# Value-bias differences kept on 8 partitions of SBUF, and the spread loads that read them there

### Which function is being tuned?

```python
def _cross_attention(q_in, kv_in, wq, bq, wk, bk, wv, bv, wo, bo, bias_k, bias_v):
    qh = (q_in @ wq + bq).reshape(b, q_len, H, K)
    kh = (kv_in @ wk + bk).reshape(b, t, H, K)
    vh = (kv_in @ wv + bv).reshape(b, t, H, K)
    kh = jnp.concatenate([kh, jnp.broadcast_to(bias_k, (b, 1, H, K))], axis=1)
    vh = jnp.concatenate([vh, jnp.broadcast_to(bias_v, (b, 1, H, K))], axis=1)
    logits = jnp.einsum('bqhk,bthk->bhqt', qh, kh) / scale
    weights = jax.nn.softmax(logits, axis=-1)
    ctx = jnp.einsum('bhqt,bthk->bqhk', weights, vh).reshape(b, q_len, H * K)
    return ctx @ wo + bo
...
x = res + _cross_attention(h, xf_1, ...)      # layer 1
x = res + _cross_attention(h, xf_2, ...)      # layer 2, the same context here
h = jax.nn.gelu(h @ w_fc1 + b_fc1, approximate=False) @ w_fc2 + b_fc2
```

### Which lines change?

The DRAM tile, the write to it and its semaphore are gone. The first spread waits for the subtraction itself, after the first two loads of value weights and the first of key weights have been issued. Each spread reads its row from the partition of `beta_s` that holds it, with a step of zero over the 128 copies.

```diff
--- before.py
+++ after.py
@@ -178,7 +178,6 @@
         woH, woL = sb("woH", [P, 2, QUAD, HID], F32R), sb("woL", [P, 2, QUAD, HID], F32R)
         bv_s, beta_s = sb("bv_s", [QUADS, 2, QW]), sb("beta_s", [QUADS, QW])
         beta = sb("beta", [P, 2, QW])
-        beta_rows = nc.dram_tensor("beta_rows", (QUADS, QW), F32).ap()
         kb_d = sb("kb_d", [P, LAYERS * HEADS])
         kb_s = sb("kb_s", [P, LAYERS * HEADS])
         kbH, kbL = sb("kbH", [P, LAYERS * HEADS], F32R), sb("kbL", [P, LAYERS * HEADS], F32R)
@@ -221,7 +220,7 @@
             sem("d_" + n) for n in ("ct", "mask", "x", "rows", "w1", "w2", "out")]
 
         d_wv, d_wk, d_wq, d_beta = [[sem(f"d_{n}{i}") for i in range(2)] for n in ("wv", "wk", "wq", "beta")]
-        d_bv, d_rows_out = sem("d_bv"), sem("d_rows_out")
+        d_bv = sem("d_bv")
         d_wo = [sem(f"d_wo{h}") for h in range(2)]
 
         c_hi, c_lo = sem("c_hi"), sem("c_lo")
@@ -323,10 +322,9 @@
                 if n >= 2:
                     sp.wait_ge(v_add, TT * (n - 2) + TT)
                 if n == 0:
-                    sp.wait_ge(d_rows_out, 16)
-                src = beta_rows[n]
-                sp.dma_start(beta[:, n % 2, :], bass.AP(tensor=src.tensor, offset=src.offset,
-                                                        ap=[[0, P], [1, QW]])).then_inc(d_beta[n % 2], 16)
+                    sp.wait_ge(beta_done, 1)
+                src = beta_s[n:n + 1, :].unsqueeze(1).to_broadcast([1, P, QW])
+                sp.dma_start(beta[:, n % 2, :], src).then_inc(d_beta[n % 2], 16)
 
             def load_wq(n):
                 if n >= 2:
@@ -359,8 +357,6 @@
             sp.dma_start(mask8[:, :], mask_rows).then_inc(d_mask, 16)
             sp.dma_start(flat(w0v_s[:, :, :]), w0v).then_inc(d_w0v, 16)
             sp.dma_start(flat(ct_raw[:, :, :]), ctx_t).then_inc(d_ct, 16)
-            sp.wait_ge(beta_done, 1)
-            sp.dma_start(beta_rows, beta_s[:, :]).then_inc(d_rows_out, 16)
             load_wv(0)
             load_wk(0)
             load_wv(1)
```

### What did one profiled run look like?

The page is one execution under the profiler, slowest core; times in us unless marked ns, Lnnn a source line. Parts: engine busy times, 40 slices in busy tenths (PEclk is TensorE's granted clock), DMA queues, the critical chain, the costliest instruction groups (busy, mean ns, idle before and its releaser), DMA issues.

```text
span 152.9 us, 3298 instructions; the slowest of 8 cores (148.1 to 152.9 us)
## 1 busy us (share of the span) xinstructions
PE 143.2 (94%) x1088; PEld 129.4 (85%) x1088; DVE 104.6 (68%) x328; ACT 101.3 (66%) x275; POOL 73.0 (48%) x78
## 2 busy tenths in 40 slices
PE   7788599999999999999979999999999999999992
PEld 7665368877778999999969989999999999979992
DVE  2448355876857569878298893757998998853471
ACT  3534655799778669879776767565979667636550
POOL 3404654389536009847595990001977966300000
PEclk9999758999999999999999999999999999999999
DMA  5889999999999237999894794003939322000000
GB/s 91 199 233 277 147 227 197 220 160 329 302 135 289 112 88 228 122 287 106 279 330 154 169 317 174 32 4 83 396 66 239 117 69 69 4 0 0 4 0 34
DMA packets 9265, 24.04 MB, mean 157 GB/s; under 512 B 1168, under 2 KB 2064, under 8 KB 8992
## 3 DMA queue, kind: packets, MB, share of 16 engines
q1 hardware_dynamic: 9248, 23.82, 61.0%
HBM read 23.67 MB, written 0.15 MB: 156 GB/s over the span
## 4 chain that ended last, share of the span: by engine, by line
PE 52%; DMA 22%; DVE 6%; ACT 5%; issue 5%; SPq 4%; POOL 3%; ACTq 0%; DVEq 0%
DMA wv_raw<-wv 11%; PE ring L434 6%; DMA wo_raw<-wo 6%; PE a_ps L586 6%; PE ring L268 6%; PE ring L270 6%; PE ring L269 6%; PE pt_ps L495 4%; ACT pr L719 4%; DVE pr L868 3%; DMA beta_rows<-beta_s 3%; DMA bv_s<-bv_rows 2%; PE ring L668 2%; PE o_ps L268 2%; PE o_ps L270 2%
## 5 line engine op out<-in xcount | busy, mean ns | idle before, releaser
L1086 POOL TENSOR_TENSOR woL<-wo_raw,woH 128x512 fp32r<-128x512 f32 x15 | 19.3, 1283 | 28.4 <-DVE woH L908 28.4
L1078 POOL TENSOR_TENSOR wvL<-wv_raw,wvH 128x512 fp32r<-128x512 f32 x15 | 19.9, 1335 | 13.3 <-ACT wvH L710 13.3
L1078 POOL TENSOR_TENSOR wkL<-wk_raw,wkH 128x512 fp32r<-128x512 f32 x16 | 20.7, 1308 | 7.2 <-ACT wkH L710 7.1
L868 DVE TENSOR_SCALAR_CACHE_REDUCE pr<-pr,rs 128x256 f32<-128x256 f32 x48 | 21.1, 477 | 0.8
L268 PE MATMUL ring<-ctxH,wkH 128*128 128x256 f32 x64 | 19.0, 297 | 0.0
L719 ACT ACTIVATE pr<-sc,nb 128x257 f32<-128x257 f32 x32 | 14.9, 476 | 4.4 <-DVE nb L861 4.2
L495 PE MATMUL pt_ps<-ident,pr 128*128 128x128 f32 x96 | 15.7, 288 | 2.3 <-DVE pr L868 2.1
L270 PE MATMUL ring<-ctxH,wkL 128*128 128x256 f32 x64 | 17.8, 279 | 0.0
L269 PE MATMUL ring<-ctxL,wkH 128*128 128x256 f32 x64 | 17.8, 279 | 0.0
L727 ACT ACTIVATE pt<-pt_ps 128x512 f32<-128x512 f32 x24 | 14.2, 592 | 5.0 <-PE pt_ps L495 4.9
L434 PE MATMUL ring<-hT,wq_raw 128*128 128x128 f32 x128 | 16.9, 275 | 0.0
(11 more groups left out here) (123 smaller groups left out, 375.7 us busy)
## 6 DMA issues: line engine op xcount, KB each, us to landing
wv_raw<-wv SPq DMA_DIRECT2D x8, 512.0 KB, 8.0
wk_raw<-wk SPq DMA_DIRECT2D x8, 512.0 KB, 8.2
wq_raw<-wq SPq DMA_DIRECT2D x8, 512.0 KB, 6.9
wo_raw<-wo SPq DMA_DIRECT2D x16, 256.0 KB, 5.3
beta<-beta_rows SPq DMA_DIRECT2D x8, 256.0 KB, 8.1
w_s<-w SPq DMA_DIRECT2D x2, 1024.0 KB, 9.7
w0o_s<-w0o SPq DMA_DIRECT2D x1, 512.0 KB, 12.6
rows_b<-out_rows SPq DMA_DIRECT2D x1, 384.0 KB, 14.0
```

Source lines behind the costliest of these rows:

```text
L868: t = dve.tensor_scalar(pr[:, s % 2, h, 0:SEQ], pr[:, s % 2, h, 0:SEQ], rs[:, s % 2, h:h + 1], None, ALU.mult, ALU.add, accum_out=told[:, ...
L1078: pool.tensor_tensor(half(flat(lo[:, n % WSLOTS]), h), half(raw[:, n % 2, :], h), as_f32(half(flat(hi[:, n % WSLOTS]), h)), ALU.subtract). ...
L1086: pool.tensor_tensor(half(flat(woL[:, n % 2]), h), half(wo_raw[:, :], h), as_f32(half(flat(woH[:, n % 2]), h)), ALU.subtract).then_inc(wo_ ...
```

### How fast was the old version?

| what | value |
|---|---|
| median of 3 runs | 154.75 us |
| profiled execution, its own time | 154.69 us |
| its span, slowest core | 152.9 us |
| spans of the 8 cores | 148.1 to 152.9 us |
| TensorE busy | 143.2 us (94%) |
| VectorE, ScalarE, GpSimd busy | 104.6, 101.3, 73.0 us |
| HBM read | 23.67 MB |
| spread loads | x8, 256 KB each, median 8.1 us from issue to landing |

### What was predicted before the run?

Loads bound the first part, then TensorE with loads close behind. Eight spreads at 7.5 us add 60 us of DMA time; partly hidden, with faster later loads and 3.8 us given back, 18 us remain: 154.75 + 18 = 173 us, range 151.5 to 190.

### What happened to the run time?

The kernel now needs 15.7% more time.

The changed kernel takes 179.87 us (median of 4 runs, 179.25 to 182.11), against 154.93 us for the kernel before, run beside it. The ratio is 1.1575, with a 95% interval of 1.1486 to 1.1665: 24.9 us slower. One of the four runs, that of 182.11 us, was in a slower state, and the ratio leaves it out. The profiled span is 177.4 us (core 6); the spans of the eight cores lie between 173.6 and 177.4 us, so every core pays.

What follows compares the result with a forecast made beforehand.

Steps and rivals of the forecast that it cites:

- The rate of one partition: Source of the spreads: one partition gives no more than one of sixteen DMA engines, 26 GB/s, so a spread takes 10 us.
- The extra time of a spread: Each of eight spreads: 10 us from one partition against about 2.2 us before, some 7.5 us more.
- The earlier start: Load-bound head: without the DRAM trip the first spread and all behind it start 3.83 us sooner, giving at most 3.8 us.
- how much of the added DMA time costs time: Whole kernel: of 60 us added DMA time, some 18 us remain after idle time, faster later loads and 3.8 us given back.
- 26 us of idle DMA time: Between 8 and 119 us, mostly 42 to 60 and 75 to 110 us: idle DMA time to hide part of the spreads.
- the loads behind: DMA queue: loads behind each slow spread are held up; no separate size given.

### Why the direction was right and the amount too small

**The main cause.** A spread load copies one 2 KB row to all 128 partitions of SBUF. The kernel went from 154.93 to 179.87 us because each of the eight spread loads now reads its row 128 times from one partition of SBUF. While one ran alone, the sixteen DMA engines were over 80% busy and moved 28 GB/s, so that 262 KB take 9.4 us, and every load behind it in the one queue was held up. With the order and waits of the changed kernel but the rows read from an input in DRAM, the kernel took 153.1 us. With one row from each of the 128 partitions of SBUF, the first spread issued at 11.6 in place of 7.5 us, it took 153.23 us. With sixteen source partitions, each read eight times, it took 153.61 us. So neither the new order nor SBUF as a source nor rereading costs the time; reading one partition does.

**The rate of one partition: right.** The forecast took one partition to give what one of sixteen DMA engines carries in a wide load, 414 / 16 = 26 GB/s, and so 10 us a spread. Measured were 28 GB/s, and 11.1 to 11.2 us from issue to landing for the quickest of each core. Less the 9.4 us of moving, an estimated 1.7 us is fixed. The Trainium skill, "SBUF — State Buffer", section "Door 1: The DMA port swizzle", states 27.6 GB/s measured for partitions 0 to 3. The trace agrees.

**It looks like a path of neighbours rather than a partition.** With sixteen neighbouring source partitions, the shortest landing was 4.3 us; with sixteen standing eight apart it was 3.0 us on the slowest core. Less the same 1.7 us this is an estimated 2.6 and 1.3 us, against 9.4 us for one: shares of about 1/4 and 1/7. If each partition had its own limit of 28 GB/s, both would have moved at up to 16 x 28 = 448 GB/s, in 0.6 us. The same section of the Trainium skill puts partitions 0 to 15 on 4 of 16 ports, and its formula gives 8 ports for every eighth partition. The landings agree with both.

**The extra time of a spread: near for one that runs alone, too large for the others.** The forecast had 7.5 us: 10 us for the new spread less 2.2 us for the old one, which is 7.8. The 2.2 us came from a rate of 121 GB/s in one microsecond of the old kernel, when the load of query weights issued 0.5 us after the spread could be moving too. As means over the eight cores the seventh spread, with a quiet queue, took 4.4 us to land before and 11.2 us after, 6.8 us more. The third to sixth and the last took 2.5 to 4.7 us more, as the old spreads themselves had needed 6.4 to 9.7 us there.

**The earlier start: it gave next to nothing.** The forecast allowed it 3.8 us at most, and 1.7 us for the loads of weights ahead of the first spread, which are three and not two. With DRAM rows in the new order the first spread was issued 3.95 us earlier (mean of the eight cores), but the fourth load of value weights at 26.8 us against 26.7 before: the lead was gone. That kernel is 155.28 - 153.1 = 2.2 us faster than the one before, yet its lead in the issues appears only after 73 us, and the kernel that reads 128 own rows, whose first spread starts no earlier than before the change, is as fast.

**The step that failed: how much of the added DMA time costs time.** The forecast charged eight times 7.5, 60 us of DMA time, and kept 18 us of it, for a time of 173 us. Its own terms, 26 us of idle DMA time and 3.8 us given back, leave 30 us; nothing in the trace stood behind the step from 30 to 18. Measured, the packets of the queue took 117.1 us in place of 93.3, 23.8 us more and not 60, and the kernel took 24.9 us more. So the charge was too large, and so was the part taken as hidden. The two errors worked against each other, and that 173 us came as near as it did is in part luck. Three things were missed in what stays hidden.

First, the place. Over the kernel with rows from the input in DRAM the change costs 179.87 - 153.1 = 26.8 us. With one-partition reads in the first three spreads alone the kernel took 159.5 us, so 20.4 us of the 26.8 come from the last five, though the fourth and the seventh lay where the DMA engines had idle time before (busy share 0.66 from 42 to 60 us, 0.57 from 75 to 110 us). Where a spread is needed soon after its issue, idle DMA time elsewhere is no help. VectorE was ready for the one issued at 103.99 us at 110.4 us, 6.4 us later. Before, the seventh spread landed in 5.4 us at most on any core; now it took 11.26 us, VectorE waited 4.9 us for it, and TensorE 3.3 us for VectorE.

Second, the loads behind. The forecast named them and gave them no price. On the slowest core TensorE stopped five times for over 1 us from 28 us on, 17.1 us together. Two of the stops, 1.5 and 3.3 us, were waits for a spread. The other three, 12.4 us, were waits for a load queued behind one: 4.5 us for output weights of the first stage, 3.2 us through VectorE for output weights that took 10.2 us to land, and 4.7 us for query weights issued right behind the last spread, which took 12.8 us.

Third, the clock. The forecast counted no cost for it, but after such a stop TensorE ran at half its clock, 1.2 in place of 2.4 GHz: idle from 112.7 to 116.07 us, it was granted 0.50 from 118 to 120 us.

```profile
112.00:114.00 2.00, 0.74 (x7) 0.54 (x5) 0.00 (x0) 1.06 (x3) 0.00 (x0) 1.00 0.78 29
114.00:116.00 2.00, 0.00 (x0) 0.00 (x0) 0.68 (x2) 0.00 (x0) 0.00 (x0) 1.00 0.09 13
116.00:118.00 2.00, 1.93 (x12) 1.94 (x13) 1.21 (x3) 0.53 (x2) 0.00 (x0) 0.72 0.00 0
118.00:120.00 2.00, 2.00 (x12) 2.00 (x11) 0.61 (x2) 0.09 (x1) 0.00 (x0) 0.50 0.00 0
```

(Columns: stretch, length, busy time of TensorE, its weight loads, VectorE, ScalarE and GpSimd, granted clock, DMA share, GB/s.) On the slowest cores the span grew by 177.4 - 152.9 = 24.5 us. TensorE's idle time grew from 9.7 to 26.0 us, by 16.3 us, and its busy time by 151.4 - 143.2 = 8.2 us for the same 1088 matmuls, at a mean clock of 0.923 for 0.978. Busy time times mean clock stayed at 140 us, so this third of the loss is the same work done at a lower clock.

**What stays open.** How the 6.4 us of the first three spreads divide between the load of the first stage's output weights that they hold up (TensorE's weight load waited 6.0 us for it) and the half clock that follows was not separated. Nor was the 2.2 us gain of the kernel with DRAM rows: most of its spreads land sooner than those that read the scratch tile in DRAM, and its first loads start earlier, and no run has one without the other. Why they land sooner is not known.

### What carries over to other kernels?

Read a row to be spread over many partitions from DRAM, or from sources that stand on many partitions far apart; here one partition gave about a sixteenth of the rate of wide loads, and in a shared queue it held up everything behind it. A trip through DRAM of 3.8 us, done once, was the cheaper choice against eight loads at 28 GB/s. When extra DMA time is weighed against idle DMA time, look at how soon each load is needed after its issue, and the loads right behind it too, and add the half-clock stretch that follows a stop of TensorE.

### What had not been expected of the hardware

Which sixteen partitions are read matters: neighbours gave a shortest landing of 4.3 to 4.4 us on all eight cores, every eighth one 3.0 to 3.5 us. Where in DRAM a row is read may matter as well: the third to sixth spread and the last landed 1.6 to 2.9 us sooner, as means over the cores, when the row came from the input and not from the tile that the kernel had written. And the later part was more sensitive than the full head: 4.1 us lost for each of the last five spreads, 2.1 us for each of the first three.
